# Six early iterations in which ScalarE takes three of four feature banks, with the routing scan and the first row normalisations re-dealt

## The chip, the cores and the metric

The kernel runs on one core of one Trainium2 chip. The metric is the device time of one execution in microseconds (us). PE is TensorE (PEld its weight loads), DVE VectorE, ACT ScalarE, POOL GpSimd, SP SyncE, which issues DMAs.

## The reference

Input x is (16, 256, 128) in float32, that is 4096 tokens of width 128, taken here as 32 tiles of 128 tokens. Every row is normalised to zero mean and unit variance (xn). Two branches read xn, and the output is x + attention + expert layer:

- Attention, 16 heads of width 8: q, k, v = xn W + b. Each head's q and k go through a 64-wide feature map, `relu(q @ rw) + EPS`, which makes 1024 features of q and of k for each token. Then, in each of the 16 batches, kv = sum over tokens of kfeat x v, the numerator is qfeat @ kv, the denominator qfeat @ (sum of kfeat), and the quotient is projected by Wo.
- Expert layer: logits = xn @ wr + br choose the best of 8 experts for each token; gelu(xn @ w1[e] + b1[e]) @ w2[e] + b2[e] is scaled by a gate made from the two largest logits.

## The kernel before

All is float32, with semaphores and one instruction order for each engine written out by hand. There are three stages.

**Stage 1, chunks.** Eight chunks c of four tiles. DVE computes the statistics (`row_stats`, L757), ACT the standard deviation (`deviation`, L649), DVE its reciprocal (`row_scale`, L767). The four tiles are then normalised by POOL and DVE: `NORM[c]` (L49) says how many of them POOL takes, 0 in chunk 0 and 3 in every other; DVE takes the rest. PE transposes the four tiles (`turn_rows`, L425), ACT evicts them (`save_xnT`, L654, line 657), PE makes q and k for the chunk (`project_qk`, lines 438 and 439) and then v together with the logits (`project_v`, line 447); ACT evicts all of these (lines 662 and 667). In PE's order the transposes of chunk c+1 stand ahead of the q and k of chunk c, from chunk 1 on. ACT's order begins deviation(0), deviation(1), save_xnT(0), deviation(2); later `deviation(c + 4)` stands at the end of round c, ahead of save_xnT(c + 2). DVE also finds the top expert in batches of eight tiles (`find_top`, `pick`).

**Stage 2, sixteen iterations, one for each batch.** In iteration i PE runs: key features of batch i (`k_features`, line 477) into four banks, the tiles feat[0] and feat[1] of 1024 columns each; from i = 2 the outputs of batch i-2 (line 523); from i = 4 the output projection of batch i-4 (line 540); query features of batch i (`q_features`, line 488) into the same four banks; transposes (lines 532, 508, 512); and kv (`key_values`, line 499). Before PE may write the query features, both halves of the key features must have been evicted, and before the next key features both halves of the query features:

```
            def q_features(b):
                pe.wait_ge(k_act, b + 1)
                pe.wait_ge(k_dve, b + 1)
```

ACT evicts feat[0] (lines 695 and 702, one Relu of 1024 columns), DVE feat[1] (lines 877 and 884, one max with 0 of 1024 columns), at the same time. On ACT, from i = 2, `save_outputs(i - 2)` (line 711, two of 256 columns) stands between the two, and `save_turned(i)` (line 720) after them. On DVE the routing stands there in pieces: `pick` and `scan_rows` (line 834) in iteration 0, `count_slots` in 1, `place_rows` in 2, `place_gates` in 3, `compare_slots` in 4, `name_experts` in 5, and from 4 on `residual` (line 891). After the query features come `list_earlier` in iteration 0, `token_rows` and `mask_kv` (line 911). The rank matmuls of PE in iteration 1 need what `list_earlier` writes. POOL adds biases, and in iterations 4 to 14 moves three tiles of rows an iteration into expert order (line 380), let go by the key and query features of that iteration.

**Stage 3, 39 expert slots.** PE runs up (line 591), a transpose (583) and down (601) for each slot; ACT the gelu (738), DVE the gate and bias (961), POOL adds each slot's rows into the output by an indirect DMA (`put`, line 412). The first `put` waits until all sixteen attention results (`residual`, then a store by SP, line 286) have landed in the output.

Of the kernel before, what the change touches and what calls it, by code (L numbers as in the profile page):

```python
# [10 lines left out]
ACT = mybir.ActivationFunctionType  # L11
AX = mybir.AxisListType

P = 128
# [7 lines left out]
GH = H // G  # L22
GD = GH * DK
NC = H * F // P
# [8 lines left out]
CHUNKS = NBATCH // CB  # L33
# [12 lines left out]
H_RING = 4  # L46
HID = 3
REGS = 3
NORM = [0] + [3] * (CHUNKS - 1)  # L49
WX = I + IB  # L50
LN_EPS = 1e-5
EPS = 1e-6
# [2 lines left out]
def build(nc, x, Wq, bq, Wk, bk, Wv, bv, Wo, bo, rw, w1, b1, w2, b2, wr, br, out):  # L55
    ctx = ExitStack()
    with ctx:
        def sb(name, shape, dt):
            return ctx.enter_context(nc.sbuf_tensor(name, shape, dt))
# [49 lines left out]
        k_feat = [sb(f"k_feat{n}", [P, G * K * 2, P + 1], F32) for n in range(2)]  # L109
        q_feat = [sb(f"q_feat{n}", [P, NC, S], F32) for n in range(2)]  # L110
# [47 lines left out]
        feat = [ctx.enter_context(nc.psum_tensor(f"feat{n}", [P, 1024], F32)) for n in range(2)]  # L158
# [44 lines left out]
        k_act, k_dve, q_act, q_dve = sem("k_act"), sem("k_dve"), sem("q_act"), sem("q_dve")  # L203
# [114 lines left out]
        def _(pool):  # L318
# [15 lines left out]
            def normalise(c):  # L334
                pool.wait_ge(rstd_ready, c + 1)
                for t in range(c * CT, c * CT + NORM[c]):
                    ins = pool.tensor_scalar(rows_all[:, t, 0:D], x_all[:, t // K, (t % K) * D:(t % K + 1) * D],  # L337
# [305 lines left out]
        @block.scalar  # L643
        def _(act):
            act.wait_ge(eps_ready, 1)
            act.activation(warm[:, :], ln_eps[:, :], ACT.Sqrt)


            def deviation(c):  # L649
                act.wait_ge(mv_ready, c + 1)  # L650
                t = slice(c * CT, (c + 1) * CT)
                act.activation(std[:, t], meanvar[:, t, 1], ACT.Sqrt, bias=ln_eps[:, 0:1]).then_inc(std_ready, 1)

            def save_xnT(c):  # L654
                act.wait_ge(xnT_ps, c + 1)
                due(act, v_ps, 2 * c - 2)
                act.activation(xnT[c % 2][:, :], xnT_bank[c % 2], ACT.Copy).then_inc(xnT_ready, 1)

            def save_qk(c, n):
                bank, bias, dst = ((q_bank, bq_col, q_all), (k_bank, bk_col, k_all))[n]  # L660
                act.wait_ge(qk_ps, 2 * c + n + 1)
                act.activation(dst[:, c * CN:(c + 1) * CN], bank[c % 2], ACT.Identity, bias=bias[:, 0:1]).then_inc(qk_saved, 1)

            def save_v(c, h):
                act.wait_ge(v_ps, 2 * c + h + 1)
                at = K * (CB * c + h)
                act.activation(v_all[:, at:at + K, :], v_bank[h], ACT.Copy) \
                    .then_inc(v_saved, 1)

            deviation(0)  # L670
            deviation(1)
            save_xnT(0)
            deviation(2)
            act.wait_ge(wts_in, 16 * 6)
            for c in range(CHUNKS):
                if c == 0:
                    save_qk(c, 0)
                if c + 1 < CHUNKS:
                    save_xnT(c + 1)
                if c > 0:  # L680
                    save_qk(c, 0)
                save_qk(c, 1)
                if c == 0:
                    deviation(3)
                for h in range(CB):
                    save_v(c, h)
                if c + 4 < CHUNKS:
                    deviation(c + 4)
            act.activation(warm[:, :], ln_eps[:, :], ACT.Exp)

            def k_relu(b):
                s = b % 2
                act.wait_ge(kf_ps, b + 1)
                due(act, kv_ps, b - 1)
                act.activation(k_feat[s][:, 0:2 * GH, 0:P], feat[0][:, :].rearrange("p (c n) -> p c n", n=P), ACT.Relu) \  # L695
                    .then_inc(k_act, 1)

            def q_relu(b):
                s = b % 2
                act.wait_ge(qf_ps, b + 1)  # L700
                due(act, o_ps, b - 1)
                act.activation(q_feat[s][:, 0:NC // 2, :].rearrange("p c n -> p (c n)"), feat[0][:, :], ACT.Relu) \  # L702
                    .then_inc(q_act, 1)

            def save_outputs(b):
                s = b % 2
                act.wait_ge(o_ps, b + 1)
                act.wait_ge(bias_ready, b + 1)
                due(act, pkT_ps, b - 1)
                for par in range(2):  # L710
                    act.activation(pk[s][:, par, :], o_bank[:, par * S:(par + 1) * S], ACT.Identity,  # L711
                                   bias=o_bias[s][:, par:par + 1]).then_inc(pk_ready, 1)

            def save_turned(i):
                lo = 0 if i <= NBATCH else S
                hi = 2 * S if i >= 3 else S
                act.wait_ge(turn_ps, i)
                due(act, o_ps, i - 2)
                due(act, wo_ps, i - 4)
                act.activation(ka[i % 2][:, lo:hi], kt_bank[:, lo:hi], ACT.Copy).then_inc(ka_ready, 1)  # L720

            act.wait_ge(mask_ready, 9)
            for i in range(NBATCH):
                k_relu(i)
                if i == 1:
                    act.wait_ge(gate_in, 1)
                    act.activation(gate_e[:, :], gate_d[:, :], ACT.Exp).then_inc(gate_exp, 1)
                if i >= 2:
                    save_outputs(i - 2)
                q_relu(i)  # L730
                if i >= 1:
                    save_turned(i)

            def gelu(j):
                act.wait_ge(hid_ps, j + 1)
                due(act, y_ps, j - H_RING + 1)
                for a in range(IB):
                    act.activation(hidden_T[j % H_RING][:, a * P:(a + 1) * P], hid_bank[j % HID][:, a * P:(a + 1) * P], ACT.Gelu,  # L738
                                   bias=w1_slot[j % W1_RING][:, I + a:I + a + 1]).then_inc(hid_ready, 1)

            act.activation(warm[:, :], ln_eps[:, :], ACT.Gelu)
            save_outputs(14)
            save_turned(16)
            save_outputs(15)
            save_turned(17)
            gelu(0)
            gelu(1)
            save_turned(18)
            gelu(2)
            for j in range(3, SLOTS):  # L750
                gelu(j)

        @block.vector
        def _(dve):
# [77 lines left out]
            def scan_rows():  # L832
                flat = lambda m: m[:, :, :].rearrange("p e t -> p (e t)")
                then(dve.tensor_tensor_scan(flat(upto), flat(keep), flat(onehot), 0.0, ALU.mult, ALU.add))

            def list_earlier():
                dve.tensor_tensor(earlier[:, :, :], upto[:, :, :], onehot[:, :, :], ALU.subtract).then_inc(spread, 2)
                dve.tensor_tensor(gate_d[:, :], top8[:, :, 1], top8[:, :, 0], ALU.subtract).then_inc(gate_in, 1)
# [32 lines left out]
                dve.tensor_scalar(expert_no[:, :], expert_f[:, :], float(E - 1), None, ALU.min).then_inc(placed, 1)  # L871

            def k_relu(b):
                s = b % 2
                dve.wait_ge(kf_ps, b + 1)
                due(dve, kv_ps, b - 1)
                dve.tensor_scalar(k_feat[s][:, 2 * GH:4 * GH, 0:P], feat[1][:, :].rearrange("p (c n) -> p c n", n=P),  # L877
                                  0.0, None, ALU.max).then_inc(k_dve, 1)

            def q_relu(b):  # L880
                s = b % 2
                dve.wait_ge(qf_ps, b + 1)
                due(dve, o_ps, b - 1)
                dve.tensor_scalar(q_feat[s][:, NC // 2:NC, :].rearrange("p c n -> p (c n)"), feat[1][:, :],  # L884
                                  0.0, None, ALU.max).then_inc(q_dve, 1)

            def residual(b):
# [29 lines left out]
            for i in range(NBATCH):  # L917
                k_relu(i)
                if i == 0:
                    pick(CHUNKS // 2 - 1)  # L920
                    scan_rows()
                if i == 1:
                    count_slots()
                if i == 2:
                    place_rows()
                if i == 3:
                    place_gates()
                if i >= 4:
                    residual(i - 4)
                if i == 4:  # L930
                    compare_slots()
                if i == 5:
                    name_experts()
                q_relu(i)
                if i == 0:
                    list_earlier()
                if i >= 2:
                    token_rows(i - 2)
                mask_kv(i)
                if i == 1:  # L940
                    find_first()
# [68 lines left out]
```

## Time and profile before

| | |
|---|---|
| median of 3 runs | 218.32 us (217.41 to 218.95) |
| profiled execution: time, span | 218.47 us, 216.4 us |
| mean granted TensorE clock in the span | 0.982 |
| busy: PE, PEld | 201.2 us (93%), 162.8 us (75%) |
| busy: DVE, ACT, POOL | 131.1 us (61%), 124.1 us (57%), 140.7 us (65%) |

The span runs from the first to the last instruction of the profiled execution; 2.07 us of its time lie around it. Stage 1 ends and stage 2 begins near 34.5 us, stage 3 begins near 130 us. Starts are counted from the span's start. The ends of matmuls are modelled, and a busy PE need not be a PE at its peak.

### The profile page before, as it was taken

To read this page: it belongs to the slowest core of one execution; us is meant where nothing else is said; L and a number is where in the kernel's file an instruction comes from. 1 tells how busy PE (TensorE), PEld (TensorE's weight loads), DVE (VectorE), ACT (ScalarE), POOL (GpSimd) and SP (SyncE) were. 2 spreads that over 40 slices of the span, in tenths; PEclk is the share of its full clock that TensorE was granted. 3 is DMA by queue.
4 is the path that set the end of the run, shared out by engine and by line. 5 is a ranking of instruction groups with operands and counts; after the bars stand their busy time and mean duration, and the time that the engine had idled before them with its cause. 6 is when DMAs were issued, how large, how long until landed. Compare 5 with 4: busy or idle time off the path is not lost. (4 is left out here: it accounts for less than half of the span.)

```text
span 216.4 us, 6736 instructions
## 1 busy us (share of the span) xinstructions
PE 201.2 (93%) x2291; PEld 162.8 (75%) x2291; DVE 131.1 (61%) x422; ACT 124.1 (57%) x293; POOL 140.7 (65%) x163
## 2 busy tenths in 40 slices
PE   6789996989999999999999999999999999999960
PEld 6466764556676676767766767999999999999960
DVE  5877744779777666677777673554544445544440
ACT  3366988345546655556556585656665555666520
POOL 2498941232188877878778510078888888888885
PEclk9999999699999999999999999999999999999996
DMA  4929999990012111112114882199999999999141
GB/s 134 272 48 266 213 116 255 299 233 6 3 49 64 64 61 55 46 52 64 64 50 114 270 231 70 48 232 199 178 207 215 204 215 199 194 213 198 10 36 10
DMA packets 32192, 29.53 MB, mean 136 GB/s; under 512 B 5505, under 2 KB 24481, under 8 KB 32161
## 3 DMA queue, kind: packets, MB, share of 16 engines
q1 hardware_dynamic: 25520, 24.88, 46.1%
q0 software_dynamic: 6640, 4.24, 12.3%
q8 instruction: 19, 0.31, 0.7%
q14 instruction: 13, 0.10, 0.2%
HBM read 20.17 MB, written 11.49 MB: 146 GB/s over the span
## 5 line engine op out<-in xcount | busy, mean ns | idle before, releaser
L412 POOL DMA_INDIRECT out<-k_all,slots_all x39 | 61.1, 1567 | 23.6 <-issue 23.3
L738 ACT ACTIVATE q_all<-feat,w_slot 128x128 f32<-128x128 f32 x156 | 44.5, 368 | 28.3 <-PE feat L591 20.8
L591 PE MATMUL feat<-v_all,w_slot 128*128 128x128 f32 x312 | 41.2, 275 | 0.0
L380 POOL DMA_INDIRECT sorted_x<-rows_all,place_i x32 | 31.9, 995 | 13.0 <-PE feat L477 8.0
L591 PEld LDWEIGHTS feat<-v_all,w_slot 128*128 128x128 f32 x312 | 38.0, 192 | 0.0
L695 ACT ACTIVATE k_feat<-feat 128x1024 f32<-128x1024 f32 x16 | 16.4, 1024 | 19.8 <-PE feat L477 19.8
L702 ACT ACTIVATE q_feat<-feat 128x1024 f32<-128x1024 f32 x16 | 16.4, 1027 | 15.5 <-PE feat L488 15.5
L884 DVE TENSOR_SCALAR q_feat<-feat 128x1024 f32<-128x1024 f32 x16 | 19.6, 1225 | 8.8 <-PE feat L488 8.8
L488 PE MATMUL feat<-q_all,rw_bd 32*128 32x256 f32 x256 | 18.8, 408 | 3.8 <-DVE k_feat L877 1.9
L337 POOL TENSOR_SCALAR rows_all<-x_all,meanvar,rstd 128x128 f32<-128x128 f32 x21 | 16.8, 811 | 7.8 <-DVE rstd L770 7.7
L601 PE MATMUL o_bank<-w_sb,q_all 128*128 x160 | 21.2, 275 | 0.0
L877 DVE TENSOR_SCALAR k_feat<-feat 128x1024 f32<-128x1024 f32 x16 | 19.6, 1223 | 2.6 <-PE feat L477 2.4
L601 PE MATMUL kt_bank<-w_sb,q_all 128*128 x152 | 20.1, 275 | 0.0
L601 PEld LDWEIGHTS o_bank<-w_sb,q_all 128*128 128x128 f32 x160 | 19.4, 192 | 0.0
L477 PE MATMUL feat<-rw_bd,k_all 32*128 32x256 f32 x256 | 19.0, 406 | 0.3 <-DVE q_feat L884 0.2
L601 PEld LDWEIGHTS kt_bank<-w_sb,q_all 128*128 128x128 f32 x152 | 18.5, 192 | 0.0
L499 PE MATMUL kv_bank<-k_feat,v_ones 128*32 128x129 f32 x512 | 18.3, 285 | 0.0
L377 POOL TENSOR_TENSOR x_all<-x_all,bias_vro 128x256 f32<-128x256 f32 x16 | 11.7, 732 | 9.8 <-PE feat L488 9.5
L954 DVE TENSOR_SCALAR gated_b<-b_all,slots_all 128x128 f32 x39 | 11.4, 293 | 10.5 <-issue 10.5
L711 ACT ACTIVATE pk<-o_bank,o_bias 128x256 f32<-128x256 f32 x32 | 13.4, 470 | 7.6 <-PE o_bank L523 7.6
L523 PE MATMUL o_bank<-q_feat,ka 128*32 128x256 f32 x256 | 17.1, 385 | 0.2 <-DVE attn_tok L901 0.2
L488 PEld LDWEIGHTS feat<-q_all,rw_bd 32*128 32x128 f32 x256 | 11.9, 186 | 6.9 <-ACT k_feat L695 5.1
(120 smaller groups left out, 314.5 us busy)
## 6 DMA issues: line engine op xcount, KB each, us to landing
w_slot<-w1x SPq DMA_DIRECT2D x39, 258.0 KB
sorted_x<-ones_f SPq DMA_DIRECT2D x1, 2535.0 KB, 20.2
x_all<-in_x SPq DMA_DIRECT2D x8, 256.0 KB, 4.1
w1x<-in_w SPq DMA_DIRECT2D x1, 2048.0 KB, 25.6
out<-res SPq DMA_DIRECT2D x16, 128.0 KB
slots_all<-sorted_x SPq DMA_DIRECT2D x23, 65.0 KB
out<-k_all,slots_all POOLq DMA_INDIRECT x39
slots_all<-sorted_x SPq DMA_DIRECT2D x1, 520.0 KB, 5.1
```

The lines of the kernel that those rows point to most:

```text
L337: ins = pool.tensor_scalar(rows_all[:, t, 0:D], x_all[:, t // K, (t % K) * D:(t % K + 1) * D], meanvar[:, t, 0:1], rstd[:, t:t + 1], ALU.s ...
L380: pool.indirect_dma_start(sorted_x, bass.IndirectOffsetOnAxis(ap=place_i[:, t:t + 1], axis=0), rows_all[:, t, :], None).then_inc(x_moved, 16)
L412: pool.indirect_dma_start(out_rows, bass.IndirectOffsetOnAxis(ap=slot_rows[j % SLOT_RING][:, D + 1:XW].bitcast(I32), axis=0), y_sb[j % Y_R ...
L477: ins = pe.matmul(feat[g // 2][:, at:at + GH * F], k_all[r, b * S + k * P:b * S + (k + 1) * P], rw_bd[r, :], start=True, stop=True)
L488: ins = pe.matmul(feat[g // 2][:, at:at + S], rw_bd[r, half * P:(half + 1) * P], q_all[r, b * S:(b + 1) * S], start=True, stop=True)
L499: ins = pe.matmul(kv_bank[GD * j:GD * (j + 1), par, :], v_ones[s][:, k, 2 * j + par, :], k_feat[s][:, j * 2 * K + k * 2 + par, :], start=( ...
L523: ins = pe.matmul(o_bank[GD * j:GD * (j + 1), par * S:(par + 1) * S], ka[(b + 1) % 2][:, par * P + GD * j:par * P + GD * (j + 1)], q_feat[ ...
L591: ins = pe.matmul(bank[:, a * P:(a + 1) * P], w1_slot[j % W1_RING][:, a * P:(a + 1) * P], xsT[j % X_RING][:, :], start=True, stop=True)
L601: ins = pe.matmul(bank, hidden_T[u][:, a * P:(a + 1) * P], w2_sb[:, bass.ds(e * IB * D + a * D, D)], start=(a == 0), stop=(a == IB - 1))
L738: act.activation(hidden_T[j % H_RING][:, a * P:(a + 1) * P], hid_bank[j % HID][:, a * P:(a + 1) * P], ACT.Gelu, bias=w1_slot[j % W1_RING][ ...
L877: dve.tensor_scalar(k_feat[s][:, 2 * GH:4 * GH, 0:P], feat[1][:, :].rearrange("p (c n) -> p c n", n=P), 0.0, None, ALU.max).then_inc(k_dve, 1)
L884: dve.tensor_scalar(q_feat[s][:, NC // 2:NC, :].rearrange("p c n -> p (c n)"), feat[1][:, :], 0.0, None, ALU.max).then_inc(q_dve, 1)
```

## The change

ScalarE additionally evicts the first bank of feat[1] (512 columns): of the key features in batches 0 to 3, of the query features in batches 0 to 5. VectorE then evicts only the last bank. The semaphore of ACT rises after its second instruction. In VectorE's order of iteration 0 the routing scan moves from ahead of the query features to behind them. In chunks 1 and 2 POOL normalises two tiles and VectorE two, instead of three and one. In ScalarE's order the eviction of the first transposed chunk moves ahead of the second standard deviation.

```diff
-NORM = [0] + [3] * (CHUNKS - 1)
+WIDE = 4
+NORM = [0, 2, 2] + [3] * (CHUNKS - 3)
...
             deviation(0)
+            save_xnT(0)
             deviation(1)
-            save_xnT(0)
             deviation(2)
...
-                act.activation(k_feat[s][:, 0:2 * GH, 0:P], feat[0][:, :].rearrange("p (c n) -> p c n", n=P), ACT.Relu) \
-                    .then_inc(k_act, 1)
+                ins = act.activation(k_feat[s][:, 0:2 * GH, 0:P], feat[0][:, :].rearrange("p (c n) -> p c n", n=P), ACT.Relu)
+                if b < WIDE:
+                    ins = act.activation(k_feat[s][:, 2 * GH:3 * GH, 0:P], feat[1][:, 0:512].rearrange("p (c n) -> p c n", n=P), ACT.Relu)
+                ins.then_inc(k_act, 1)
...
-                act.activation(q_feat[s][:, 0:NC // 2, :].rearrange("p c n -> p (c n)"), feat[0][:, :], ACT.Relu) \
-                    .then_inc(q_act, 1)
+                ins = act.activation(q_feat[s][:, 0:NC // 2, :].rearrange("p c n -> p (c n)"), feat[0][:, :], ACT.Relu)
+                if b < WIDE + 2:
+                    ins = act.activation(q_feat[s][:, NC // 2:3 * NC // 4, :].rearrange("p c n -> p (c n)"), feat[1][:, 0:512], ACT.Relu)
+                ins.then_inc(q_act, 1)
...
             def k_relu(b):
-                s = b % 2
+                s, c = b % 2, 3 if b < WIDE else 2
...
-                dve.tensor_scalar(k_feat[s][:, 2 * GH:4 * GH, 0:P], feat[1][:, :].rearrange("p (c n) -> p c n", n=P),
+                dve.tensor_scalar(k_feat[s][:, c * GH:4 * GH, 0:P], feat[1][:, (c - 2) * 512:1024].rearrange("p (c n) -> p c n", n=P),
                                   0.0, None, ALU.max).then_inc(k_dve, 1)
...
             def q_relu(b):
-                s = b % 2
+                s, c = b % 2, 3 if b < WIDE + 2 else 2
...
-                dve.tensor_scalar(q_feat[s][:, NC // 2:NC, :].rearrange("p c n -> p (c n)"), feat[1][:, :],
+                dve.tensor_scalar(q_feat[s][:, c * NC // 4:NC, :].rearrange("p c n -> p (c n)"), feat[1][:, (c - 2) * 512:1024],
                                   0.0, None, ALU.max).then_inc(q_dve, 1)
...
                 if i == 0:
                     pick(CHUNKS // 2 - 1)
-                    scan_rows()
...
                 if i == 0:
+                    scan_rows()
                     list_earlier()
```

## Rows read from the trace of the kernel before

**Rows 1.** Busy time by stretch: us, then each engine's (instructions), clock, DMA, GB/s.

```profile
34.50:46.40 11.90, 9.03 (x139) 6.09 (x138) 9.10 (x30) 6.36 (x10) 3.18 (x5) 0.86 1.05 294
75.00:90.00 15.00, 15.00 (x244) 10.30 (x236) 11.14 (x26) 8.45 (x13) 11.87 (x15) 1.00 0.15 51
...
38.00:41.42 3.42, 3.42 (x48) 2.25 (x44) 2.87 (x8) 1.03 (x1) 0.73 (x1) 0.50 1.04 295
```

**Rows 2.** Waits of PE: us in total, times, longest us.

```profile
PE feat L488 <- DVE k_feat L877: 1.9, 3, 0.9
```

**Rows 3.** Timeline around stage 3's start, then the last step of the chain of waits.

```profile
138.50 0.42 DVE L891 TENSOR_TENSOR res<-w_bank,x_all 128x256 f32<-128x256 f32 x1 [1.15 <-PE w_bank L540]
141.67 1.63 POOL L412 DMA_INDIRECT out<-k_all,slots_all  x1 [11.99 <-issue]
...
212.80 1.56 POOL out L412
```

**Rows 4.** Groups by form, to 140 us: count | busy us, mean ns | idle before.

```profile
L695 ACT ACTIVATE k_feat<-feat 128x1024 f32<-128x1024 f32 x16 | 16.4, 1024 | 19.8 <-PE feat L477 19.8
L720 ACT ACTIVATE ka<-kt_bank 128x512 f32<-128x512 f32 x14 | 8.3, 594 | 0.0
...
L877 DVE TENSOR_SCALAR k_feat<-feat 128x1024 f32<-128x1024 f32 x16 | 19.6, 1223 | 2.6 <-PE feat L477 2.4
```

**Rows 5.** Timeline of ACT, iterations 0 and 1.

```profile
36.41 1.01 ACT L695 ACTIVATE k_feat<-feat 128x1024 f32<-128x1024 f32 x1
...
42.35 1.02 ACT L695 ACTIVATE k_feat<-feat 128x1024 f32<-128x1024 f32 x1 [2.19 <-PE feat L477]
43.27 0.22 ACT L727 ACTIVATE gate_e<-gate_d 128x32 f32<-128x32 f32 x1
```

**Rows 6.** Timeline of DVE, query features of iterations 0 and 1.

```profile
39.20 1.23 DVE L884 TENSOR_SCALAR q_feat<-feat 128x1024 f32<-128x1024 f32 x1 [0.24 <-PE feat L488]
...
44.99 1.23 DVE L884 TENSOR_SCALAR q_feat<-feat 128x1024 f32<-128x1024 f32 x1 [0.63 <-PE feat L488]
```

**Rows 7.** Timeline of PE, iterations 0 to 2, and the key features of iteration 6.

```profile
37.47 1.61 PE L488 MATMUL feat<-q_all,rw_bd 32*128 32x256 f32 x16 [1.82 <-ACT k_feat L695]
39.01 1.95 PE L499 MATMUL kv_bank<-k_feat,v_ones 128*32 128x129 f32 x32
40.88 1.39 PE L477 MATMUL feat<-rw_bd,k_all 32*128 32x256 f32 x16
...
43.72 1.15 PE L488 MATMUL feat<-q_all,rw_bd 32*128 32x256 f32 x16 [0.94 <-DVE k_feat L877]
...
45.16 1.09 PE L499 MATMUL kv_bank<-k_feat,v_ones 128*32 128x129 f32 x32
46.37 1.15 PE L477 MATMUL feat<-rw_bd,k_all 32*128 32x256 f32 x16
...
69.74 1.15 PE L477 MATMUL feat<-rw_bd,k_all 32*128 32x256 f32 x16 [0.23 <-DVE q_feat L884]
```

**Rows 8.** Timeline of DVE, ACT, POOL and PE in stage 1.

```profile
5.42 1.11 DVE L806 TENSOR_SCALAR rows_all<-x_all,meanvar,rstd 128x128 f32<-128x128 f32 x4
...
10.22 0.18 DVE L770 RECIPROCAL rstd<-std 128x4 f32<-128x4 f32 x1 [0.36 <-ACT std L652]
...
7.76 0.30 ACT L652 ACTIVATE std<-meanvar,ln_eps 128x4 f32<-128x4 f32 x1 [2.59 <-DVE meanvar L764]
7.97 0.58 ACT L657 ACTIVATE xnT<-kv_bank 128x512 f32<-128x512 f32 x1
...
21.55 0.30 ACT L652 ACTIVATE std<-meanvar,ln_eps 128x4 f32<-128x4 f32 x1 [1.54 <-DVE meanvar L764]
...
8.38 7.27 POOL L337 TENSOR_SCALAR rows_all<-x_all,meanvar,rstd 128x128 f32<-128x128 f32 x9 [6.12 <-DVE rstd L770]
...
13.19 0.66 PE L431 MATMUL kv_bank<-ident,rows_all 128*128 128x128 f32 x4 [0.74 <-POOL rows_all L337]
...
22.93 1.02 PE L438 MATMUL feat<-xnT,wq_sb 128*128 128x512 f32 x2
```

## The prediction

> **What bounds the kernel now.** I read the end first, then went back to where the change acts. The chain of waits ends in POOL's puts, and the timeline shows them back to back from 141.67 to the last start at 212.80 [rows 3]. They start when the last attention results have landed: the last `residual` of DVE begins at 138.50 and itself waits for PE's output projection. So whatever moves PE's sixteenth output projection moves the end by as much. The busy time by stretch shows what sets that projection: in steady iterations PE is busy 15.00 of 15.00 us, at the start of stage 2 only 9.03 of 11.90 [rows 1]. The reader is to see that nothing gained or lost before iteration 4 is given back later: PE has no slack in which to catch up, POOL's moves are let go by PE's features, and the puts follow PE.
>
> The list of waits says what PE lacks there. It waited three times for DVE's key features, 1.9 us together, in iterations 1 to 3 [rows 2], and once 1.82 us for ACT's, in iteration 0 [rows 7]. The change is aimed at DVE's half, so the question is what ACT's larger share costs.
>
> **Part 1: the key features of iterations 1 to 3.** DVE's 1024 columns take 1.22 us, ACT's 1.02 [rows 4]. After, ACT runs 1024 and then 512 columns. A second instruction on ACT starts 0.92 us after one of 1024 columns (42.35 to 43.27) [rows 5]; 512 columns out of a bank take 0.59 us [rows 4]. ACT is done 0.92 + 0.59 = 1.51 us after its start, where DVE was done after 1.22: 0.29 later. PE answers ACT faster: the key features of iteration 0 end at 36.41 + 1.01 = 37.42 and PE starts at 37.47 [rows 5, 7], 0.05 us, while DVE's query features end at 44.99 + 1.23 = 46.22 and PE starts at 46.37 [rows 6, 7], 0.15 us. Net: PE's query features start 0.29 - 0.10, about 0.20 us, later. Three iterations have the wait, so **+0.60 us**. DVE's 512 columns have no row; they lie between nothing and the 1.22 us of the whole, and at either end ACT is the later one, so their price does not enter. On ACT the gate's exponential of iteration 1 is queued behind the longer eviction, and from iteration 2 `save_outputs`; both are needed only after PE's query features, which cover them. If that cover failed, each would cost at most the 0.59 us.
>
> **Part 2: the key features of iteration 0.** Here ACT already is the last, so the 512 columns fall fully on PE: 0.92 + 0.59 - 1.01 = **+0.50 us**. What DVE gives up there wins nothing.
>
> **Part 3: the query features of iterations 0 to 5.** PE needs them for the next key features, with transposes and kv in between. In iteration 5 PE is seen waiting 0.23 us for DVE's query features [rows 7], so the 0.20 us of part 1 falls on it: +0.20. In iteration 1 the next key features start 0.15 us after DVE's end, though no idle time is listed [rows 6, 7]; I take half, +0.10. In iterations 0, 2, 3 and 4 kv covers the eviction: in iteration 0 ACT would end near 39.2 + 1.51 = 40.7, and PE's next key features start at 40.88. I take 0 for them, with an upper bound of 0.20 for each of four. Sum **+0.30 us**, bounds 0 and 1.20.
>
> **Part 4: the scan.** In iteration 0 DVE waits 0.24 us for PE before its query features, with the scan already behind it [rows 6], so nothing is gained by moving it. Behind, it is needed by the rank matmuls, which PE runs after the key features that start at 40.88 and last 1.39 us. DVE is free near 39.9 and needs under a microsecond for what is moved: **0**, and only if PE skipped its slow stretch (below) would the scan have been in the way, by some 0.3 us.
>
> **Part 5: chunks 1 and 2.** PE waits 0.74 us for POOL at 13.19, and from there on runs without a break to stage 2. POOL's nine tiles take 7.27 us, 0.81 each; DVE's four take 1.11, 0.28 each [rows 8]. Before, six tiles from 8.38 end at 13.2. After, the eviction that now goes first starts where the standard deviation stood, at 7.76 or a little before, and holds that back by 0.58 - 0.10 = 0.48 us at most. The reciprocal of chunk 2, at 10.22, comes later by 0.3 to 0.5 for this and by 0.28 for DVE's additional tile: 10.8 to 11.0. POOL starts 0.3 later and does two tiles in 1.62: 12.7 to 12.9. PE's transposes at 13.19 gain 0.3 to 0.5. A later wait eats part of it: DVE's chain runs about 0.2 us later than before from chunk 3 on, ACT's deviation at 21.55 waits for it, and the transposed chunk behind it is evicted 0.21 later and takes 0.58, as in the pair at 7.76 and 7.97: 22.34, after 22.56. With a handoff of 0.1 PE's projection, now at 22.93, could start at 22.66. So **-0.30 us**; the bounds are -0.50 and, should DVE's later chain come to bind PE in some chunk, +0.20. No DMA is issued or moved by any part.
>
> **The sum.** 0.60 + 0.50 + 0.30 - 0.30 = +1.10 us on the profiled 218.47: **219.6 us**. That execution lies 0.15 us above the median of 218.32, well inside the runs' own 217.41 to 218.95. With all costs at their lower ends (parts 1 and 3 at nothing, a gain of 0.50 in part 5) the sum is 218.5; with all at their upper ends 218.47 + 0.60 + 0.50 + 1.20 + 0.20 = 221.0.
>
> **The clock, a term of its own.** From 38.00 to 41.42 the granted clock is 0.50, that is 1.2 GHz in place of 2.4 [rows 1]; it fell after PE had stood idle for 1.82 us and rose after PE had worked without a break. Three groups of matmuls show its price: 1.61 against 1.15, 1.95 against 1.09 and 1.39 against 1.15 us [rows 7], together 1.56 us. I let it stand as it is in the sum. The Trainium skill, "TensorE: Matmul & The Clock Gate", section "The HAM clock gate", holds that the clock is halved unless recent work keeps it up, and that the point of the switch wanders from run to run. By that rule a change that lengthens PE's pause speaks for more slow time, not less, and the row of the slow stretch behind the pause agrees.
>
> **Rivals.**
> - *A second slow stretch* (slower). PE's pause in iteration 0 grows from 1.82 to about 2.3 us and the one in iteration 1 from 0.94 to 1.14. If the clock falls again after the second one, the same kinds of matmuls pay the same 1.56 us: 219.6 + 1.56 = 221.1. It decides near 43 us. For it: one fall after one pause. Against it: after the pause of 0.94 the clock stayed up. Chance 0.17.
> - *The second ScalarE instruction is hidden.* The costs of parts 1 and 3 do not reach PE, because the queue in front of it was not really empty; part 2 remains against part 5: 218.47 + 0.50 - 0.30 to 218.47 - 0.30, so 218.2 to 218.7. For it: matmul ends are modelled. Against it: the waits are listed at these lines. Chance 0.16.
> - *The slow stretch is missing or short.* 219.6 - 1.56 = 218.0. For it: the fastest run, 217.41, lies 1.06 below the profiled one. Against it: the pause gets longer. Chance 0.08.
> - *VectorE was the bound throughout.* ScalarE's additional bank costs nothing, the 1.9 us of waits for DVE go, the slow stretch too, and stage 1 gives its 0.3: 218.47 - 3.8 = 214.7. Against it: DVE itself sits idle ahead of its query features, 0.24 and 0.63 us [rows 6], and ACT's 1.51 us is longer than DVE's 1.22. Chance 0.07.
>
> **How the numbers follow.** The forecast itself has 0.52, with a range of its own of 218.7 to 220.4. More than 1% (2.2 us, about what a measurement of this kernel can tell from no change) faster is only the last rival: 0.07. More than 1% slower is the second slow stretch and the top corner of the forecast: 0.18. Within 1%: 0.75. A range of 217.6 to 221.2 holds the forecast, the two rivals near the old time and most of the second slow stretch; it leaves out the last rival and the far ends, some 0.15.
>
> **What would show it.** Right: in the changed kernel PE's query features of iterations 0 to 3 wait for ACT's second key-feature instruction, ACT's pair takes 1.5 us from first start to last end, the pause of iteration 0 is near 2.3 us, the transposes of chunk 2 start near 12.8, and stage 2 starts some 0.3 earlier. Wrong: PE's waits at line 488 shrink, or stage 2's first four iterations take less than before, or the granted clock shows no slow stretch or two.

## The result, and the profile after

| | median, us | runs | lowest and highest |
|---|---|---|---|
| before | 218.56 | 20 | 217.41 to 219.63 |
| after | 219.59 | 20 | 218.22 to 220.17 |

The ratio is 1.0045, with a 95% interval of 1.0028 to 1.0061: some 1.0 us slower, less than half a percent, and close to the 219.6 us that was forecast. One run of before beside the last two experiments took 292.95 us at a mean clock of 0.656 and is left out of every comparison.

The two profiled executions can't be laid side by side as they are. By the slow stretch I mean the few microseconds at half the clock. The execution shown of before has it in iteration 0 [rows 1]; the one taken of after has none ahead of the last matmuls and took only 218.47 us, while 16 of the 20 runs of after took 219.38 or more. So the readings below compare waits, durations and steps that the slow stretch doesn't touch, and for whole steps a kernel whose profile lacks it too.

The page of after: its span, the busy time of each engine, and the granted clock in 40 slices (tenths of full speed).

```profile
span 216.6 us, 6747 instructions
PE 199.7 (92%) x2291; PEld 161.3 (74%) x2291; DVE 126.9 (59%) x424; ACT 128.5 (59%) x303; POOL 139.4 (64%) x161
PEclk9999999999999999999999999999999999999998
```

ACT's busy time rose from 124.1 to 128.5 us and DVE's fell from 131.1 to 126.9: the work was moved as the diff says. The clock line has no slow slice before the last. Now the stretches of [rows 1], in the same columns.

```profile
34.50:46.40 11.90, 7.61 (x139) 5.19 (x139) 7.41 (x32) 8.10 (x13) 3.19 (x5) 1.00 1.05 290
75.00:90.00 15.00, 15.00 (x251) 10.34 (x240) 11.21 (x26) 8.54 (x13) 12.06 (x15) 1.00 0.16 52
```

At a clock of 1.00 the 139 matmuls of the first stretch need 7.61 us in place of 9.03, and yet PE gets no further in it: it stands idle for 4.29 us where it stood idle for 2.87. In the steady stretch PE is as full as before, 15.00 of 15.00. From the key features of iteration 6 to those of iteration 15 it takes 52.89 us (69.89 to 122.78), before 52.96 (69.74 to 122.70). So what happened lies before iteration 6, and it is not given back later, as the prediction had it.

PE's waits on the features (us in total, times, longest), which answer to [rows 2]:

```profile
PE feat L489 <- ACT k_feat L698: 4.7, 4, 2.3
PE feat L478 <- ACT q_feat L707: 1.2, 3, 0.6
```

And PE's timeline, which answers to [rows 7] (lines moved by one). Each row is start, duration, the operation, and in brackets PE's idle time before it with what ended it:

```profile
34.29 1.15 PE L478 MATMUL feat<-rw_bd,k_all 32*128 32x256 f32 x16
37.75 1.15 PE L489 MATMUL feat<-q_all,rw_bd 32*128 32x256 f32 x16 [2.31 <-ACT k_feat L698]
38.82 1.09 PE L500 MATMUL kv_bank<-k_feat,v_ones 128*32 128x129 f32 x32
40.52 1.15 PE L478 MATMUL feat<-rw_bd,k_all 32*128 32x256 f32 x16 [0.61 <-ACT q_feat L707]
...
43.30 1.15 PE L489 MATMUL feat<-q_all,rw_bd 32*128 32x256 f32 x16 [1.12 <-ACT k_feat L698]
...
46.08 1.15 PE L478 MATMUL feat<-rw_bd,k_all 32*128 32x256 f32 x16 [0.24 <-ACT q_feat L707]
...
48.85 1.15 PE L489 MATMUL feat<-q_all,rw_bd 32*128 32x256 f32 x16 [0.63 <-ACT k_feat L698]
...
69.89 1.15 PE L478 MATMUL feat<-rw_bd,k_all 32*128 32x256 f32 x16 [0.37 <-ACT q_feat L707]
```

The releaser is now ACT's second instruction every time (lines 698 and 707); before, it was DVE in every wait but the one of iteration 0. The four waits for key features went from 1.82 + 1.9 = 3.7 us to 4.7. ACT's pair and DVE's new half, as in [rows 5, 6]:

```profile
41.73 1.02 ACT L696 ACTIVATE k_feat<-feat 128x1024 f32<-128x1024 f32 x1 [1.26 <-PE feat L478]
42.66 0.59 ACT L698 ACTIVATE k_feat<-feat 128x512 f32<-128x512 f32 x1
```

```profile
39.03 0.69 DVE L889 TENSOR_SCALAR q_feat<-feat 128x512 f32<-128x512 f32 x1 [1.54 <-PE feat L489]
39.64 0.68 DVE L839 TENSOR_TENSOR_SCAN upto<-keep,onehot 128x256 bf16<-128x256 bf16 x1
41.74 0.69 DVE L882 TENSOR_SCALAR k_feat<-feat 128x512 f32<-128x512 f32 x1 [0.34 <-PE feat L478]
```

ACT's pair runs from 41.73 to 43.25, 1.52 us; DVE's 512 columns are done at 42.43, 0.82 us before ACT. The scan now stands behind DVE's query features. Stage 3 answers to [rows 3]; from the last residual, which waits for PE, to the first put it is again 3.17 us, so the end still follows PE:

```profile
138.59 0.42 DVE L896 TENSOR_TENSOR res<-w_bank,x_all 128x256 f32<-128x256 f32 x1 [1.15 <-PE w_bank L541]
...
141.76 1.63 POOL L413 DMA_INDIRECT out<-k_all,slots_all  x1 [11.99 <-issue]
```

Stage 1 of after, timelines of DVE, ACT and PE, against [rows 8]:

```profile
10.55 0.18 DVE L775 RECIPROCAL rstd<-std 128x4 f32<-128x4 f32 x1 [0.36 <-ACT std L653]
...
21.79 0.30 ACT L653 ACTIVATE std<-meanvar,ln_eps 128x4 f32<-128x4 f32 x1 [2.11 <-DVE meanvar L769]
...
12.53 0.66 PE L432 MATMUL kv_bank<-ident,rows_all 128*128 128x128 f32 x4 [0.82 <-POOL rows_all L338]
...
22.62 1.12 PE L439 MATMUL feat<-xnT,wq_sb 128*128 128x512 f32 x2
```

The transposes of chunk 2 gain 0.66 us (13.19 to 12.53), the projection behind the later deviation only 0.31 (22.93 to 22.62), and stage 2 starts at 34.29 in place of 34.49.

### The profile page after: what moved, and what is told of

Read it like the earlier page. It is cut to its first block and busy times, and to the rows that moved or that the text cites. A ratio compares the mean times of both kernels' runs of the same rounds, so it can differ in the third digit from the quotient of the medians.

```text
span 216.6 us, 6747 instructions
## 1 busy us (share of the span) xinstructions
PE 199.7 (92%) x2291; PEld 161.3 (74%) x2291; DVE 126.9 (59%) x424; ACT 128.5 (59%) x303; POOL 139.4 (64%) x161
## 5 line engine op out<-in xcount | busy, mean ns | idle before, releaser
L381 POOL DMA_INDIRECT sorted_x<-rows_all,place_i x32 | 31.9, 998 | 12.9 <-PE feat L478 7.8
L489 PE MATMUL feat<-q_all,rw_bd 32*128 32x256 f32 x256 | 18.3, 400 | 4.8 <-ACT k_feat L698 4.7
L889 DVE TENSOR_SCALAR q_feat<-feat 128x1024 f32<-128x1024 f32 (+1 forms) x16 | 16.4, 1024 | 10.1 <-PE feat L489 10.1
L338 POOL TENSOR_SCALAR rows_all<-x_all,meanvar,rstd 128x128 f32<-128x128 f32 x19 | 15.3, 814 | 9.6 <-DVE rstd L775 9.6
L882 DVE TENSOR_SCALAR k_feat<-feat 128x1024 f32<-128x1024 f32 (+1 forms) x16 | 17.4, 1090 | 2.5 <-PE feat L478 2.4
L500 PE MATMUL kv_bank<-k_feat,v_ones 128*32 128x129 f32 x512 | 17.4, 276 | 0.0
```

Of the source, the lines that this page charges most:

```text
L381: pool.indirect_dma_start(sorted_x, bass.IndirectOffsetOnAxis(ap=place_i[:, t:t + 1], axis=0), rows_all[:, t, :], None).then_inc(x_moved, 16)
L489: ins = pe.matmul(feat[g // 2][:, at:at + S], rw_bd[r, half * P:(half + 1) * P], q_all[r, b * S:(b + 1) * S], start=True, stop=True)
L500: ins = pe.matmul(kv_bank[GD * j:GD * (j + 1), par, :], v_ones[s][:, k, 2 * j + par, :], k_feat[s][:, j * 2 * K + k * 2 + par, :], start=( ...
L882: dve.tensor_scalar(k_feat[s][:, c * GH:4 * GH, 0:P], feat[1][:, (c - 2) * 512:1024].rearrange("p (c n) -> p c n", n=P), 0.0, None, ALU.ma ...
```

## Experiments

The theory is that of the prediction: ACT's second instruction lies wholly on PE's path, stage 1 gives 0.3 us back. Rivals: a clock that falls more often is the true cause, or VectorE's work ahead of the query features is.

**Stage 1 alone** (the old kernel with part 5):

```
-NORM = [0] + [3] * (CHUNKS - 1)
+NORM = [0, 2, 2] + [3] * (CHUNKS - 3)
...
             deviation(0)
+            save_xnT(0)
             deviation(1)
-            save_xnT(0)
```

> The kernel before with part 5 alone: NORM = [0, 2, 2, 3, ...] and the first xnT eviction ahead of the second standard deviation. My theory: PE starts stage 2 some 0.2 to 0.3 us earlier (34.2 to 34.3 in place of 34.49) and the time falls by as much, 0.2 to 0.3 us (ratio near 0.999). Rival (the whole loss comes from stage 1, because DVE's chain gets longer): the time rises by 0.5 us or more and stage 2 starts later.

Measured: 217.97 us against 218.64, ratio 0.9971 (0.9948 to 0.9994). PE begins stage 2 at 34.21, 0.28 us earlier, so the trace bears out the forecast 0.30; the ratio says some 0.6, with an interval that reaches down to 0.1. PE's timeline of this kernel, iterations 0 and 1, and a window of it:

```profile
37.18 1.15 PE L488 MATMUL feat<-q_all,rw_bd 32*128 32x256 f32 x16 [1.83 <-ACT k_feat L695]
...
40.08 1.15 PE L477 MATMUL feat<-rw_bd,k_all 32*128 32x256 f32 x16 [0.73 <-DVE q_feat L884]
...
42.65 2.09 PE L488 MATMUL feat<-q_all,rw_bd 32*128 32x256 f32 x16 [0.92 <-DVE k_feat L877]
```

```profile
43.00:44.00 1.00, 1.00 (x12) 0.92 (x12) 0.26 (x2) 0.00 (x0) 0.00 (x0) 0.50 0.97 252
```

Here the pause of 1.83 us is passed at full clock, 1.15 us for the query features in place of 1.61, and the slow stretch comes one iteration later, behind a pause of half the length. With the clock up in iteration 0, a wait appears that the profile of before did not have: 0.73 us for DVE's query features.

**Key features alone** (parts 1 and 2):

```
+                if b < 4:
+                    ins = act.activation(k_feat[s][:, 2 * GH:3 * GH, 0:P], feat[1][:, 0:512].rearrange("p (c n) -> p c n", n=P), ACT.Relu)
...
+                s, c = b % 2, 3 if b < 4 else 2
```

> The kernel before with the key features of batches 0 to 3 alone evicted three banks to one. My theory: +1.1 us (0.50 in iteration 0, 0.20 in each of iterations 1 to 3), with PE's waits at the query features moving from DVE to ACT's second instruction. Rival one (the second instruction is hidden): within 0.2 us of the time before. Rival two (VectorE was the bound): the 1.9 us of PE's waits for DVE go and the time falls by 1 us or more.

Measured: 219.62 against 218.64, ratio 1.0039 (1.0019 to 1.0059), some 0.85 us. Its profile has the slow stretch in nearly the same place as before, so the two can be compared over the whole of it. Single steps can't: it falls on other matmuls here (the query features of iteration 0 take 2.07 us, before 1.61; the next key features 1.15, before 1.39).

```profile
38.00 2.07 PE L488 MATMUL feat<-q_all,rw_bd 32*128 32x256 f32 x16 [2.31 <-ACT k_feat L697]
...
44.50 1.15 PE L488 MATMUL feat<-q_all,rw_bd 32*128 32x256 f32 x16 [1.12 <-ACT k_feat L697]
...
49.92 1.15 PE L488 MATMUL feat<-q_all,rw_bd 32*128 32x256 f32 x16 [0.62 <-ACT k_feat L697]
```

From PE's key features of iteration 0 to those of iteration 6 it takes 36.28 us, before 35.25: +1.03, where parts 1 and 2 were put at 1.10. The four waits alone grew by 0.99. Most of the loss is here; neither rival holds.

**Query features alone** (part 3, with no wider key features):

```
+                if b < 6:
+                    ins = act.activation(q_feat[s][:, NC // 2:3 * NC // 4, :].rearrange("p c n -> p (c n)"), feat[1][:, 0:512], ACT.Relu)
...
+                s, c = b % 2, 3 if b < 6 else 2
```

> The kernel before with the query features of batches 0 to 5 alone evicted three banks to one. My theory: +0.3 us, most of it in iterations 1 and 5; where the clock does not fall, PE also waits for it in iteration 0. Rival one (hidden): 0. Rival two (VectorE was the bound): below the time before, by up to the 0.23 us wait of iteration 6's key features.

Measured: 218.87 against 218.64, ratio 1.0009 (0.9986 to 1.0032): by itself not to be told from nothing. The trace shows where it bites, two waits in all:

```profile
46.67 1.15 PE L477 MATMUL feat<-rw_bd,k_all 32*128 32x256 f32 x16 [0.23 <-ACT q_feat L704]
...
70.23 1.15 PE L477 MATMUL feat<-rw_bd,k_all 32*128 32x256 f32 x16 [0.40 <-ACT q_feat L704]
```

These are behind iterations 1 and 5, the two that the prediction named, and no others. The wait expected in iteration 0 where the clock stays up could not show, since this execution has its slow stretch there; the profile of after has it, 0.61 us.

**Filling the pause.** If the clock is its own term, PE kept at work in iteration 0 should win it back. The old kernel with 14 transposes of the identity behind the key features of iteration 0:

```
                 k_features(i)
+                if i == 0:
+                    keep_warm(14)
```

> The kernel before with 14 more transposes of the identity on PE behind the key features of iteration 0, into a bank that nothing reads until it is written again; the output is unchanged. They fill about 1.5 of the 1.82 us pause. My theory (the pause is what lets the clock fall): the granted clock stays at 1.00 from 36 to 46 us in every run, and the median falls by 0.8 to 1.1 us, less than the 1.56 us of slow matmuls because PE then waits for the query features of iteration 0. Rival (the clock falls there for another reason, or the fill itself delays PE): no change or slower.

Measured: 217.89 against 218.64, ratio 0.9979 (0.9963 to 0.9996), some 0.46 us by the ratio and 0.75 by the medians, less than the 0.8 to 1.1 that was said. Its profiled execution (218.63 us) happens to have the slow stretch in stage 1; the window is of that, the rows of iteration 0:

```profile
10.00:11.00 1.00, 1.00 (x2) 0.33 (x1) 0.60 (x5) 0.59 (x2) 1.00 (x2) 0.50 0.94 319
```

```profile
36.62 1.75 PE L453 MATMUL kt_bank<-ident 128*128 128x128 f32 x14
38.52 1.15 PE L488 MATMUL feat<-q_all,rw_bd 32*128 32x256 f32 x16
...
41.42 1.15 PE L477 MATMUL feat<-rw_bd,k_all 32*128 32x256 f32 x16 [0.73 <-DVE q_feat L886]
```

The transposes end at 38.37, ahead of ACT's key features at 38.46, so they delay nothing, and the clock stays up behind them. That it does so in every run, as was said, is not shown: one execution is profiled, and 3 of the 12 runs have a mean clock below 0.988.

**The same test for the kernel after**, with more fill, and the old kernel filled likewise beside it (4 to 8 transposes in stage 1, 14 in iteration 0 and 6 in iteration 1 for the old one; 6, 18 and 8 for the new one):

```
-            keep_warm(4)
+            keep_warm(8)
...
+                if i == 0:
+                    keep_warm(14)
...
+                    keep_warm(6)
```

> The kernel before with identity transposes in PE's three pauses: 4 more in stage 1 (ahead of the first projections), 14 behind the key features of iteration 0, 6 in iteration 1; the output is unchanged. It is the reference for the next one. My theory (every pause can let the clock fall): 1.00 throughout up to 200 us in nearly every execution, median near 217.6, 0.8 to 1.1 us under the kernel before, and a narrower spread than with iteration 0 filled alone. Rival (the pauses of stage 1 and iteration 1 do not matter): no better than iteration 0 filled alone, 217.89.

> The changed kernel with the same three pauses filled (2 more in stage 1, 18 and 8 in stage 2). My theory (the change loses mainly through ScalarE's second instruction): it stays 0.7 to 1.0 us above the kernel before with its pauses filled, which is the change's cost at a steady clock. Rival (the change loses because its longer pauses let the clock fall more often): with the pauses filled the two are within 0.3 us of each other.

Measured: the old kernel filled 218.67 against 218.35, ratio 1.0005 (0.9975 to 1.0035); the new one filled 218.99, ratio 1.0031 (1.0005 to 1.0057). The medians lie 0.32 us apart. That is nearer to the rival (within 0.3 us) than to the theory (0.7 to 1.0), but with intervals of some 0.3% either way, and runs that spread from 217.62 to 220.12 and from 218.27 to 220.32, the times decide nothing between the two. The profiles do, for PE: neither has a slow stretch ahead of the last matmuls, and from iteration 0 to 6 the old one takes 34.35 us, the new one 35.57: +1.22 with the clock out of the account. So the clock does not make the whole difference. How much of it it makes stays open here.

The old kernel missed its 217.6 us by more than 1 us. That it won nothing by its fill is not explained by PE: in its profile the sixteenth key features start 0.88 us earlier than before (121.82, before 122.70), and yet the first put starts later than in [rows 3]:

```profile
137.63 0.42 DVE L894 TENSOR_TENSOR res<-w_bank,x_all 128x256 f32<-128x256 f32 x1 [1.15 <-PE w_bank L540]
...
142.55 1.63 POOL L412 DMA_INDIRECT out<-k_all,slots_all  x1 [13.74 <-issue]
```

From the last residual to the first put it is 4.92 us; in the other eleven profiles it is 3.16 or 3.17. POOL waits for the first slot's result and for the last stores. Neither looks late in this trace: the slot's result is done at 139.27 (before 140.15), and the traffic that follows the last store is over by 139.50 (before by 140.25). What held the put for 1.75 us more is not settled.

**VectorE's queue ahead of the query features.** Two versions that shorten the pause by moving the load of ACT's table into stage 1 and `find_top(3)` behind the key features of iteration 0, the second with the parts 4 and 5 and fill besides:

```
+                if c + 2 == CHUNKS:
+                    act.activation(warm[:, :], ln_eps[:, :], ACT.Exp)
...
-            act.activation(warm[:, :], ln_eps[:, :], ACT.Exp)
...
-                if c % 2 == 1:
+                if c % 2 == 1 and c + 1 < CHUNKS:
                     find_top(c // 2)
...
                 if i == 0:
+                    find_top(CHUNKS // 2 - 1)
                     pick(CHUNKS // 2 - 1)
```

> The kernel before with what bounds the pause of iteration 0 taken away in another way: ScalarE loads the table for Exp right behind the last transposed chunk, where it otherwise waits for PE, and VectorE finds the last top experts behind the key features of iteration 0. Both engines can then evict from 35.65 us on. My theory: the pause shrinks from 1.82 to about 1.35 us, worth 0.4 to 0.5 us, and more where the clock then stays up. Rival (ScalarE falls behind in stage 1, or the routing now delays the query features of iteration 0): the gain is 0, or it is lost.

> The kernel before with part 5 of the change (stage 1), the scan behind the query features, the early table load and late top experts, and the pauses filled (2, 9 and 6 transposes); each engine keeps its two banks. My theory: the gains add up, 0.3 + 0.45 + 0.8 us, so 216.9 to 217.3, below both kernels. Rival (the gains replace one another, since the filled pause leaves less clock to win): 217.5 or more.

Measured: 220.99 against 218.35, ratio 1.0114 (1.0081 to 1.0146), and 218.18, ratio 1.0016 (0.9983 to 1.0048). Of the first, PE in iteration 0 and 1:

```profile
37.22 1.15 PE L488 MATMUL feat<-q_all,rw_bd 32*128 32x256 f32 x16 [1.53 <-DVE k_feat L877]
...
41.63 1.15 PE L477 MATMUL feat<-rw_bd,k_all 32*128 32x256 f32 x16 [2.25 <-DVE q_feat L884]
...
44.21 2.08 PE L488 MATMUL feat<-q_all,rw_bd 32*128 32x256 f32 x16 [0.92 <-DVE k_feat L877]
```

The pause fell from 1.82 to 1.53 us, DVE became the last, and what was moved behind the key features stood in the way of the query features: 2.25 us. The gain turned into a larger wait one step on, and from iteration 0 to 5 PE takes 30.79 us, before 28.95; all six runs have a mean clock below 0.988. The second has the same wait, smaller, and its rival (217.5 us or more) came true:

```profile
40.77 1.15 PE L477 MATMUL feat<-rw_bd,k_all 32*128 32x256 f32 x16 [1.52 <-DVE q_feat L887]
```

**The two gains together, and the scan.** Part 5 with the 14 transposes, and the same with part 4:

```
-                    scan_rows()
                 if i == 1:
                     count_slots()
...
                 if i == 0:
+                    scan_rows()
                     list_earlier()
```

> The old kernel with part 5 of the change (chunks 1 and 2 normalised half by VectorE, the transposed chunk 0 evicted earlier) and 14 identity transposes behind the key features of iteration 0, which PE runs while it would stand idle. Theory: the gains of the two, 0.9971 and 0.9979 alone, come from different places (stage 1 begins stage 2 0.2 to 0.3 us earlier, the transposes keep the clock up in iteration 0), so together some 0.995 of the old kernel, with medians near 217.4. Rival: both gains are the same one, that more executions go without the slow stretch; then together no more than either alone, 0.997 to 0.998.

> As the kernel beside it, and the scan moved behind the query features of iteration 0 (part 4 of the change, alone). Theory: with the clock up in iteration 0 the scan stands in VectorE's way ahead of the query features, where PE was seen to wait 0.73 us for them; moved, that wait falls to about 0.4 to 0.5 and the time by 0.2 to 0.3 us (0.999 of the kernel beside it). Rival: what VectorE does before it (the key features and the pick) ends too late anyway, so the wait stays at 0.7 and the times agree within 0.1 us.

Measured: 217.51 us against 218.22, ratio 0.9974 (0.9953 to 0.9994), and 217.42, ratio 0.9975 (0.9949 to 1.0001). The first is faster than the kernel before, but its ratio is no lower than that of part 5 alone (0.9971): the rival for the sum of the gains stands, though the interval nearly reaches 0.995. On the scan both ideas missed something. PE's timeline without the move, and then with it:

```profile
34.22 1.15 PE L477 MATMUL feat<-rw_bd,k_all 32*128 32x256 f32 x16
...
40.10 1.15 PE L477 MATMUL feat<-rw_bd,k_all 32*128 32x256 f32 x16 [0.74 <-DVE q_feat L886]
...
42.67 1.15 PE L488 MATMUL feat<-q_all,rw_bd 32*128 32x256 f32 x16 [0.92 <-DVE k_feat L879]
...
45.32 1.15 PE L477 MATMUL feat<-rw_bd,k_all 32*128 32x256 f32 x16
```

```profile
34.50 1.15 PE L477 MATMUL feat<-rw_bd,k_all 32*128 32x256 f32 x16
...
40.13 1.15 PE L477 MATMUL feat<-rw_bd,k_all 32*128 32x256 f32 x16 [0.49 <-DVE q_feat L886]
...
42.94 1.15 PE L488 MATMUL feat<-q_all,rw_bd 32*128 32x256 f32 x16 [1.15 <-DVE k_feat L879]
...
45.58 1.15 PE L477 MATMUL feat<-rw_bd,k_all 32*128 32x256 f32 x16
```

The move takes 0.25 us from the wait for query features, as the theory said, and adds 0.23 to the next wait for key features. DVE shows why, in its timeline of the second kernel:

```profile
39.90 0.68 DVE L836 TENSOR_TENSOR_SCAN upto<-keep,onehot 128x256 bf16<-128x256 bf16 x1
...
41.57 1.22 DVE L879 TENSOR_SCALAR k_feat<-feat 128x1024 f32<-128x1024 f32 x1
```

The key features of iteration 1 have no idle time in front of them any more (without the move it is 0.48 us): the scan now stands ahead of them, and DVE reaches them late. From iteration 0 to 2 it is 11.10 us without the move and 11.08 with it.

## Why the prediction was right

To read each step of PE at a steady clock, here are the starts of PE's key features (us) of the profiles, from their timelines. Those of after and of the kernel with part 5 and 14 transposes have no slow stretch in stage 2, so the lengths of their steps can be compared. Of the latter the 14 transposes cost no time: from key to query features of iteration 0 it takes 37.20 - 34.22 = 2.98 us, before 37.47 - 34.49 = 2.98.

| iteration | 0 | 1 | 2 | 3 | 4 | 5 | 6 |
|---|---|---|---|---|---|---|---|
| before | 34.49 | 40.88 | 46.37 | 51.90 | 57.60 | 63.44 | 69.74 |
| after | 34.29 | 40.52 | 46.08 | 51.75 | 57.65 | 63.48 | 69.89 |
| part 5 and 14 transposes | 34.22 | 40.10 | 45.32 | 50.85 | 56.56 | 62.39 | 68.68 |
| after less that, by step | | +0.35 | +0.34 | +0.14 | +0.19 | 0.00 | +0.12 |

- **Part 1, right.** The waits for key features grew from 0.94 to 1.12 in iteration 1, by 0.18, and in iterations 2 and 3 the steps by 0.14 and 0.19, where 0.20 was said for each. The pair took 1.52 us, said 1.51. The 0.15 us from DVE's end to PE's start was read at 46.37, where PE shows no wait; at a listed wait it is the same (DVE's key features of iteration 1 run from 42.35 to 43.57, PE starts at 43.72).
- **Part 2, right.** The pause went from 1.82 to 2.31: +0.49, said +0.50.
- **Part 3, right in sum, with one place missed.** Iteration 5 costs 0.12 by its step and 0.14 by its wait (0.23 to 0.37), said 0.20. Iteration 1 costs some 0.16 (the step's 0.34 less part 1's 0.18), said 0.10. In iteration 0 the forecast let kv cover the eviction, from a profile in which kv ran at half the clock. At full clock kv is too short: PE waits 0.61 us for ACT. That does not add to the time, because the old order waits there as well, 0.74 us for DVE behind its scan. So this step as a whole costs 0.35 and not the 0.50 of part 2.
- **Part 4, right by another reason than the one given.** The prediction said the scan would matter by 0.3 us only if PE skipped its slow stretch. PE does skip it in many executions, and the scan then does stand in the way; but alone its move wins 0.02 us, for DVE then comes to the next key features late. In the kernel after it should not matter at all, by its rows: DVE stands idle for 1.54 us before its query features of iteration 0, more than the scan's 0.68, and ACT is the last.
- **Part 5, right in size, its inside less so.** Chunk 2's transposes came at 12.53, said 12.7 to 12.9, for the reciprocal came at 10.55, said 10.8 to 11.0. The later wait took its share as forecast: ACT's deviation went from 21.55 to 21.79, and the projection starts at 22.62, said 22.66. Stage 2 starts 0.20 us earlier, and 0.28 with part 5 alone, said 0.30. Executions differ by as much: it starts at 34.49 to 34.63 in five profiles without part 5 (leaving out the one whose stage 1 ran slow) and at 34.21 to 34.51 in six with it, 0.21 earlier in the mean.

The steps add to 1.14 us, where parts 1 to 3 held 1.40; less the 0.20 of stage 1 that is 0.94, where 1.10 was said. The runs gave 1.03 by medians and 0.98 by the ratio. The three parts measured alone sum to less, 0.85 + 0.20 - 0.63 = 0.42 us, but each has an interval of some 0.4 to 0.5 us either way, so this speaks neither for it nor against it.

- **The clock, wrong in its price and in what was read into it.** "It fell after PE had stood idle for 1.82 us" was taken as the cause. After passed a longer pause, 2.31 us, with the clock at 1.00; part 5 alone kept it through 1.83 and lost it behind 0.92; the fill of iteration 0 had it in stage 1. So the place is not bound to that pause. The Trainium skill, "TensorE: Matmul & The Clock Gate", section "The HAM clock gate", says that the point at which the clock comes up in a row of matmuls varies from run to run, and puts that at half a microsecond either way. No run here shows that figure, which is for the rise; where the clock falls, the profiles differ by far more: at 38.0, 42.5 and 9.3 us in those of before, of part 5 alone and of the 14 transposes. The price of the stretch was put at 1.56 us, the sum of what the matmuls take longer. PE loses only 0.79 by it, 35.25 us from iteration 0 to 6 where the table's third row has 34.46, for at full clock PE waits 0.74 us for DVE in iteration 0.
- **The clock's share, and luck.** Runs whose mean clock was 0.988 or more are 46 of 86 for before (those beside the experiments), 4 of 20 for after, 3 of 12 with the key features alone, 9 of 12 with the 14 transposes and 11 of 12 for after with its pauses filled. This is a rough mark of the runs without the stretch: the clock is also at half behind the last matmuls, and the profile of the old kernel with all pauses filled has 0.986 without any other slow stretch. By it, longer pauses go with more runs below the mark, and filled ones with fewer. Compared like with like, after's median is 218.41 against 218.06 in the runs at the mark or above (4 and 46) and 219.62 against 218.93 below it (16 and 40): +0.35 and +0.69 us, and the rest of the loss would be that after lies below it more often. The forecast charged the whole 1.10 to parts 1 to 5 at an unchanged clock. The steps of the profiles say 0.94 for these, the marked runs say less, and with four runs on one side the two are not reconciled. That ScalarE's second instruction makes PE wait is shown; that it makes up all of the 1.0 us is not, and the nearness of 1.10 to 1.03 may be in part luck.
- **The rivals.** No profile shows two slow stretches ahead of the last matmuls. The profile of after shows none, which the prediction had named as a sign of being wrong and as its third rival; 16 of the 20 runs lie where the forecast put them, so that rival describes the profiled execution and the few beside it. VectorE was not the bound: with less work on DVE PE's waits grew. The second ScalarE instruction was not hidden.

## What to carry to other kernels

Where two engines share one eviction, the split is judged by who ends last: a further ACT instruction of 512 columns put ACT's end off by 0.50 us, from 1.02 to 1.52, and taking 0.5 us from DVE won nothing, since ACT then ended 0.3 us later than DVE had. A wait taken away in a pipeline of two buffers is to be followed one step on before it is counted, as the scan and the earlier table load show. And one profile shows one place of a slow clock: steps should be costed at both clock levels, with the waits that come up at the faster one, and runs compared by clock as well as by median.

## What the runs showed of the hardware

- The slow stretch of the clock at 0.50 began at 9.3, between 37.8 and 38.1, at 42.5 or at 44.3 us in profiles of nearly the same program, and was missing in six of twelve (the clock behind the last matmuls aside).
- Between the last residual and the first put, 3.16 or 3.17 us in eleven profiles, one execution took 4.92, with the last store's traffic over and DVE done earlier than before. A gain of 0.88 us on PE was lost in it.
- A pause was filled at no cost to PE: 14 transposes of 1.75 us in all, put in front of matmuls that wait for ACT, left the distance from the key features to the query features at 2.98 us.
